# Edge attention in a two-network GNN: scores taken from keys that stay in PSUM, pair by pair

## Chip, cores and metric

The kernel runs on one core of one Trainium2 chip. The metric is the device time in microseconds (us); the median of three runs of the kernel before is 4628.77 us. Every time of a single instruction below comes from one profiled execution.

## What is computed

A three-layer graph network on 50000 nodes with 128 features is followed by a two-layer graph transformer with four heads. Only the transformer bears on the change. Cut to what matters:

```python
q = (x @ Wq + bq).reshape(n, HEADS, C)        # C = 32, HEADS = 4
k = (x @ Wk + bk).reshape(n, HEADS, C)
v = (x @ Wv + bv).reshape(n, HEADS, C)
e = (edge_attr @ We).reshape(-1, HEADS, C)    # one row per edge, 50000 edges
k_j = k[src] + e
v_j = v[src] + e
alpha = einsum('ehc,ehc->eh', q[dst], k_j) / sqrt(C)
# softmax of alpha over the edges of one dst, then out = sum(attn * v_j) + x @ Wskip
```

The edges are sorted by dst.

## The kernel before

The kernel is a chain of phases with a barrier of all engines behind each. `score_phase` (L1632) runs twice, once per transformer layer (`conv` 0 and 1), followed each time by `softmax_phase` (L2259 is its first arithmetic on VectorE). One call of `score_phase` works through 56 units (NU) of 7 edge columns (J) of 128 edges, so 392 columns. All is fp32.

For each unit of a call:

- **GpSimd (POOL)**, L1669: seven indirect DMAs, here called gathers, each bringing the 128 source rows of one column into H. H has six buffers (KB); before a buffer is filled again, the engine waits until TensorE has transposed it.
- **TensorE (PE)**: `transposes` (L1786) turns the seven columns into psA; ScalarE copies them to hsT (L1775); `products` (L1795 the bias, L1800 the weights) makes keys and values side by side in psB, in four banks. A bank holds a pair of columns (PAIRS: 2, 2, 2, 1), so 512 elements a partition, 256 in the last. A bank is written again only after VectorE has marked its last reading (semaphore `kv`). PE transposes unit k and then multiplies unit k - 1.
- **SyncE (SP)**: its DMA queue loads queries Q and edge embeddings E two units ahead, and stores the values to `vj` in DRAM (L1687).
- **VectorE (DVE)**: `fill` (L1719) makes seven predicated copies of 128 elements in Q, each after the one before, so that every edge has the query of its dst. `keys_and_values` (L1735) adds E to one bank of keys and values and writes both to the tile KV in SBUF. `scores` multiplies the keys of the whole unit with the queries (L1744, 896 elements), adds up by head (L1747) and scales into alpha (L1751).

The order on DVE is written by hand: one fill, then bank 0, fill, bank 1, fill, bank 2, fill, bank 3, three fills, `scores`. The fills are those of unit k, the banks and the scores those of unit k - 1. DVE instructions do not wait for each other unless the code says so: `own.wait()` waits for all that DVE itself has marked.

Lines of the profile that the text names: L1669 gather, L1719 fill, L1735 addition, L1744 product with the queries, L1747 and L1751 sums and scale, L1786 transposes, L1795 and L1800 products of PE, L1687 the store, L1698 the wait for its landing at the end of the phase.

Of the kernel before, what the change touches and what calls it, by code (L numbers as in the profile page):

```python
# [10 lines left out]
ALU = mybir.AluOpType  # L11
# [3 lines left out]
P = 128  # L15
J = 7
# [48 lines left out]
def fresh_semaphores(nc, st, names):  # L65
    assert len(names) <= len(st.pool), len(names)
    nc.gpsimd.sem_clear(range(st.pool[0].num, st.pool[-1].num + 1))
    nc.all_engine_barrier()
    return dict(zip(names, st.pool))


def edge_unit(table, u):

    return table.rearrange("(p t) d -> p (t d)", p=P)[:, u * J * table.shape[1]:(u + 1) * J * table.shape[1]]
# [1557 lines left out]
def score_phase(nc, st, conv, table, qe):  # L1632

    EC, NR, NU = st.EC, st.NR, st.NU
    KB, QB, VB, AHEAD = 6, 4, 3, 2
    names = (["fence", "step", "tp", "hs", "y", "kv", "fill", "kq", "red"]
             + [f"q{k}" for k in range(QB)] + [f"e{k}" for k in range(QB)] + [f"vs{k}" for k in range(VB)])
    s = fresh_semaphores(nc, st, names)
    q_in, e_in, v_st = ([s[f"{n}{k}"] for k in range(b)] for n, b in (("q", QB), ("e", QB), ("vs", VB)))
# [4 lines left out]
    unit = lambda v: NU - 1 - v  # L1644
    with ExitStack() as ctx:
        sb = lambda n, sh, d=F32: ctx.enter_context(nc.sbuf_tensor(f"{n}_{st.phase}", sh, d))
        H = sb("H", [P, KB, J, P])
        Q = sb("Q", [P, QB, J, P])
        E = sb("E", [P, QB, J, P])
        q_end = sb("q_end", [P, P])  # L1650
        hsT = sb("hsT", [P, 2, UW])
        KV = sb("KV", [P, VB, J, 2, P])
        prod = sb("prod", [P, 2, J, P])
        dots = sb("dots", [P, 2, J * HEADS])
        psA, psB = st.psA, st.psB
        block = ctx.enter_context(nc.Block())

        @block.gpsimd
        def _(pool):
            nc.gpsimd.indirect_dma_start(q_end[:, :], None, qe[:, :], bass.IndirectOffsetOnAxis(st.end_i[:, 0:1], 0)  # L1660
                                         ).then_inc(st.got.sem, 16)
            st.got.n += 16
            for v in range(NU):
                if v >= KB:
                    pool.wait_ge(s["tp"], 2 * (v - KB) + 2)
                pool.sem_inc(s["fence"], 1)
                for j in range(J):
                    t = unit(v) * J + j
                    nc.gpsimd.indirect_dma_start(H[:, v % KB, j, :], None, table[:, :],  # L1669
                                                 bass.IndirectOffsetOnAxis(st.gl_i[:, t:t + 1], 0)  # L1670
                                                 ).then_inc(rows_in[v % KB].sem, 16)
                    rows_in[v % KB].n += 16

        @block.sync
        def _(sp):
            def load(v):
                if v >= QB:
                    sp.wait_ge(s["kq"], v - QB + 1)
                    sp.wait_ge(s["fill"], v - QB + 2)
                sp.dma_start(Q[:, v % QB, :, :].rearrange("p j d -> p (j d)"), edge_unit(qe, unit(v))  # L1680
                             ).then_inc(q_in[v % QB], 16)
                sp.dma_start(E[:, v % QB, :, :].rearrange("p j d -> p (j d)"), edge_unit(st.e[conv], unit(v))
                             ).then_inc(e_in[v % QB], 16)

            def store(v):
                sp.wait_ge(s["kv"], 4 * v + 4)
                sp.dma_start(edge_unit(st.vj, unit(v)).rearrange("p (j d) -> p j d", d=P), KV[:, v % VB, :, 1, :]  # L1687
                             ).then_inc(v_st[v % VB], 16)

            for v in range(AHEAD):  # L1690
                load(v)
            for k in range(NU + 2):
                if k + AHEAD < NU:
                    load(k + AHEAD)
                if k >= 2:
                    store(k - 2)
            for k in range(VB):
                sp.wait_ge(v_st[k], 16 * len(range(k, NU, VB)))  # L1698

        @block.vector  # L1700
        def _(dve):
            own = Chain(dve, s["step"])

            def fill(v):

                u = unit(v)
                dve.wait_ge(q_in[v % QB], 16 * (v // QB + 1))
                if v == 0:
                    dve.wait_ge(st.got.sem, st.got.n)
                else:  # L1710
                    dve.wait_ge(s["fill"], v)
                before = None
                for j in range(J - 1, -1, -1):
                    t = u * J + j
                    after = q_end[:, :] if v == 0 and j == J - 1 else (
                        Q[:, v % QB, j + 1, :] if j < J - 1 else Q[:, (v - 1) % QB, 0, :])
                    if before is not None:
                        dve.wait_ge(s["step"], before)
                    ins = nc.vector.copy_predicated(Q[:, v % QB, j, :], st.goes_on_i[:, t:t + 1].broadcast_to([P, P]),  # L1719
                                                    after)  # L1720
                    if j:
                        own.mark(ins)
                        before = own.n
                    else:
                        ins.then_inc(s["fill"], 1)
                    yield

            def keys_and_values(v, b):
                lo, n = PAIRS[b]
                if b == 0:  # L1730
                    dve.wait_ge(e_in[v % QB], 16 * (v // QB + 1))
                    if v >= VB:
                        dve.wait_ge(v_st[v % VB], 16 * (v // VB))
                dve.wait_ge(s["y"], 4 * v + b + 1)
                nc.vector.tensor_tensor(KV[:, v % VB, lo:lo + n, :, :],  # L1735
                                        psB[:, b, 0:n * 2 * P].rearrange("p (j c d) -> p j c d", c=2, d=P),
                                        E[:, v % QB, lo:lo + n, :].unsqueeze(2).broadcast_to([P, n, 2, P]), ALU.add
                                        ).then_inc(s["kv"], 1)

            def scores(v):  # L1740
                u = unit(v)
                dve.wait_ge(s["kv"], 4 * v + 4)
                dve.wait_ge(s["fill"], v + 1)
                nc.vector.tensor_tensor(prod[:, v % 2, :, :], KV[:, v % VB, :, 0, :], Q[:, v % QB, :, :], ALU.mult  # L1744
                                        ).then_inc(s["kq"], 1)
                dve.wait_ge(s["kq"], v + 1)
                nc.vector.tensor_reduce(dots[:, v % 2, :], prod[:, v % 2, :, :].rearrange("p t (h c) -> p (t h) c",  # L1747
                                                                                         h=HEADS),
                                        AX.X, ALU.add).then_inc(s["red"], 1)
                dve.wait_ge(s["red"], v + 1)  # L1750
                own.mark(nc.vector.tensor_scalar(  # L1751
                    st.alpha[:, :, u * J:(u + 1) * J].rearrange("p h t -> p t h"),
                    dots[:, v % 2, :].rearrange("p (t h) -> p t h", h=HEADS), scale, None, ALU.mult))

            for k in range(NU + 1):
                cols = fill(k) if k < NU else iter(())
                next(cols, None)
                for b in range(len(PAIRS)):
                    if k >= 1:
                        keys_and_values(k - 1, b)  # L1760
                    next(cols, None)
                for _ in cols:
                    pass
                if k >= 1:
                    scores(k - 1)
            own.wait()
# [583 lines left out]
def build(nc, a, out):  # L2350
# [23 lines left out]
    with ExitStack() as ctx:  # L2374
# [49 lines left out]
        run(resid_phase)  # L2424
        run(resid_fix_phase)
        run(score_phase, 0, st.hx, st.q1e)
        run(softmax_phase)
        run(weighted_phase)
        run(conv_fix_phase, 0)
        run(score_phase, 1, st.c1, st.q2e)  # L2430
        run(softmax_phase)
        run(scatter_phase, out)
# [27 lines left out]
```

## Time and profile before

| | before |
|---|---|
| median of 3 runs | 4628.77 us (4626.77 to 4637.3) |
| the profiled execution | 4645.16 us, span 4643.4 us |
| DVE busy | 3349.2 us, 72% |
| PE busy | 3135.1 us, 68% |
| POOL busy | 2804.8 us, 60% |
| ACT busy | 2070.0 us, 45% |
| gathers of `score_phase`, first call | 2586.9 to 3092.1 us of the span |
| gathers of `score_phase`, second call | 3483.2 to 3991.6 us of the span |

The page of the profile lists busy time by engine, then the costliest groups of instructions. A row of a group reads: line, engine, operation, what it writes and reads, shape, count, busy time, mean ns of one, idle time of its engine just before it and what ended that. Shares over the whole span are averages over sixteen phases, so the two calls of `score_phase` have to be read by themselves.

### The profile page before, as it was taken

What the parts mean: (1) busy time and instruction counts of PE and PEld (TensorE: products, weight loads), DVE (VectorE), ACT (ScalarE), POOL (GpSimd) and SP (SyncE); (2) the same over time, 40 slices, a digit from 0 to 9 for tenths busy, and PEclk for the clock granted to TensorE, in tenths of its full rate; (3) what the DMA queues carried; (4) which work ended last, traced back from release to release, by engine and by line L of the source; (5) the groups of instructions that cost most, each with busy time, mean ns of one, the idle gap of its engine ahead of it and who ended that gap; (6) DMA issues with size and microseconds to landing.
All of it is one profiled execution on the core that took longest, in us unless ns stands there. A gap on an engine that the chain in (4) does not pass through costs nothing. (4 is left out here: it accounts for less than half of the span.)

```text
span 4643.4 us, 52239 instructions
## 1 busy us (share of the span) xinstructions
PE 3135.1 (68%) x13816; PEld 2068.1 (45%) x13816; DVE 3349.2 (72%) x7515; ACT 2070.0 (45%) x5449; POOL 2804.8 (60%) x2813
## 2 busy tenths in 40 slices
PE   7247776688882656637888588864767888466663
PEld 2035554466662444424545344443554444244431
DVE  9768887999983777747776376679975666765552
ACT  8147776677773777735666111102431111033331
POOL 0067775777725777657775677740007777257776
PEclk9679999899996666657777687776987777688886
DMA  4057776899974888859998566746976666387772
GB/s 149 24 169 255 251 258 216 249 299 299 295 240 160 298 297 297 281 196 341 353 347 334 165 199 203 208 139 229 374 294 188 205 195 208 92 305 248 242 242 74
DMA packets 609630, 1093.64 MB, mean 236 GB/s; under 512 B 144143, under 2 KB 348759, under 8 KB 608750
## 3 DMA queue, kind: packets, MB, share of 16 engines
q1 hardware_dynamic: 518422, 906.28, 57.9%
q0 software_dynamic: 90912, 184.01, 12.9%
q8 instruction: 112, 1.84, 0.2%
q14 instruction: 184, 1.51, 0.1%
HBM read 544.99 MB, written 583.13 MB: 243 GB/s over the span
## 5 line engine op out<-in xcount | busy, mean ns | idle before, releaser
L1800 PE MATMUL psB<-w,hsT 128*128 128x256 f32 x1568 | 570.6, 491 | 0.0
L2018 POOL DMA_INDIRECT out<-C,node_i x392 | 406.1, 1036 | 223.0 <-issue 114.2
L1775 ACT ACTIVATE hsT<-psA 128x512 f32<-128x512 f32 x224 | 114.8, 542 | 922.6 <-PE psA L1786 920.5
L1735 DVE TENSOR_TENSOR KV<-psB,E 128x512 f32<-128x512 f32 x448 | 277.7, 621 | 325.5 <-PE psB L1800 324.8
L912 POOL DMA_INDIRECT R<-t,src_i x392 | 389.5, 994 | 157.1 <-issue 121.1
L678 POOL DMA_INDIRECT R<-in_x,xidx_i x392 | 392.1, 1000 | 147.8 <-issue 119.3
L912 POOL DMA_INDIRECT R<-t,gl_i x392 | 397.0, 1013 | 122.8 <-issue 119.2
L1367 POOL DMA_INDIRECT R<-t,gl_i x392 | 395.1, 1008 | 123.0 <-issue 119.2
L1669 POOL DMA_INDIRECT H<-c,gl_i x392 | 389.1, 993 | 119.6 <-issue 118.6
L1669 POOL DMA_INDIRECT H<-hx,gl_i x392 | 385.9, 984 | 119.5 <-issue 119.5
L1800 PEld LDWEIGHTS psB<-w,hsT 128*128 128x128 f32 x1568 | 322.2, 231 | 147.9 <-issue 82.9
L1001 DVE SCALAR_TENSOR_TENSOR R<-R,cont 128x128 f32<-128x128 f32 x782 | 276.3, 353 | 141.2 <-DMA R<-t,gl_i 108.5
L1197 PE MATMUL psB<-w,hT 128*128 128x128 f32 x1568 | 314.7, 358 | 7.8 <-ACT hT L1102 7.8
L1545 PE MATMUL psB<-w,hT 128*128 128x256 f32 x784 | 299.7, 511 | 4.6 <-ACT hT L1501 4.6
L1786 PE MATMUL psA<-ident,H 128*128 128x128 f32 x784 | 148.7, 348 | 220.4 <-DMA H<-hx,gl_i 111.7
L1197 PEld LDWEIGHTS psB<-w,hT 128*128 128x128 f32 x1568 | 261.9, 251 | 70.9 <-issue 58.1
L1184 PE MATMUL psA<-ident,X 128*128 128x128 f32 x784 | 137.6, 327 | 199.8 <-ACT hT L1102 106.2
L849 PE MATMUL psB<-w,hT 128*128 128x128 f32 x1568 | 241.5, 296 | 0.0
L1719 DVE COPY_PREDICATED Q<-goes_on_i,Q 128x128 f32<-128x128 int32 x782 | 234.7, 300 | 8.4 <-issue 0.2
L1786 PEld LDWEIGHTS psA<-ident,H 128*128 128x128 f32 x784 | 122.4, 182 | 253.2 <-DMA H<-hx,gl_i 124.3
L1221 PE MATMUL psB<-we,eaT 128*128 128x256 f32 x784 | 231.2, 444 | 3.2 <-ACT eaT L1136 1.6
L2082 DVE TENSOR_TENSOR C<-psB,X 128x512 f32<-128x512 f32 x112 | 70.0, 625 | 220.3 <-DMA out<-C,node_i 203.1
(413 smaller groups left out, 7701.3 us busy)
## 6 DMA issues: line engine op xcount, KB each, us to landing
sums<-R SPq DMA_DIRECT2D x224, 448.0 KB, 5.3
t<-O SPq DMA_DIRECT2D x112, 448.0 KB, 3.5
edge_emb<-E SPq DMA_DIRECT2D x112, 448.0 KB, 4.5
E<-edge_emb SPq DMA_DIRECT2D x112, 448.0 KB
vj<-KV SPq DMA_DIRECT2D x112, 448.0 KB
V<-vj SPq DMA_DIRECT2D x112, 448.0 KB, 6.8
t<-O SPq DMA_DIRECT2D x56, 462.0 KB
xe<-R SPq DMA_DIRECT2D x56, 448.0 KB, 4.1
```

The lines of the kernel that those rows point to most:

```text
L678: nc.gpsimd.indirect_dma_start(R[:, u % ring, j, :], None, x[:, :], bass.IndirectOffsetOnAxis(st.xidx_i[:, t:t + 1], 0)).then_inc(rows_in[ ...
L849: ins = nc.tensor.matmul(bank[:, j * P:(j + 1) * P], hT[:, i % 2, (lo + j) * P:(lo + j + 1) * P], st.w[0][:, :], start=False, stop=(j == n ...
L912: nc.gpsimd.indirect_dma_start(R[:, u % GB, j, :], None, table[:, :], bass.IndirectOffsetOnAxis(index[:, t:t + 1], 0)).then_inc(rows_in[u ...
L1001: own.mark(nc.vector.scalar_tensor_tensor(row, before, st.cont[:, t:t + 1], row, ALU.mult, ALU.add))
L1197: ins = nc.tensor.matmul(bank[:, j * P:(j + 1) * P], hT[:, u % 2, (lo + j) * P:(lo + j + 1) * P], st.w[layer][:, :], start=False, stop=(j ...
L1367: nc.gpsimd.indirect_dma_start(R[:, u % GB, j, :], None, st.t2[:, :], bass.IndirectOffsetOnAxis(st.gl_i[:, t:t + 1], 0)).then_inc(rows_in[ ...
L1545: ins = nc.tensor.matmul(bank[:, j * 2 * P:(j + 1) * 2 * P], hT[:, u % 2, (lo + j) * P:(lo + j + 1) * P], st.w4[:, 0, 2 * P:4 * P], start= ...
L1669: nc.gpsimd.indirect_dma_start(H[:, v % KB, j, :], None, table[:, :], bass.IndirectOffsetOnAxis(st.gl_i[:, t:t + 1], 0)).then_inc(rows_in[ ...
L1735: nc.vector.tensor_tensor(KV[:, v % VB, lo:lo + n, :, :], psB[:, b, 0:n * 2 * P].rearrange("p (j c d) -> p j c d", c=2, d=P), E[:, v % QB, ...
L1786: ins = nc.tensor.transpose(psA[:, 2 * (v % 2) + h, j * P:(j + 1) * P], H[:, v % KB, lo + j, :], st.ident[:, :])
L1800: ins = nc.tensor.matmul(bank[:, j * 2 * P:(j + 1) * 2 * P], hsT[:, v % 2, (lo + j) * P:(lo + j + 1) * P], st.w4[:, conv, 0:2 * P], start= ...
L2018: nc.gpsimd.indirect_dma_start(out[:, :], bass.IndirectOffsetOnAxis(st.node_i[:, t:t + 1], 0), C[:, u % OB, j * P:(j + 1) * P], None, boun ...
```

## The change

In `score_phase`, the one addition per bank becomes three instructions. The first adds E to the keys in place: it reads and writes the bank in PSUM. The second adds E to the values and writes them to V in SBUF. Then DVE waits until both have finished, and the third multiplies the keys, read from PSUM, with the queries and writes the product to SBUF. It also frees the bank for PE. The product over the whole unit is gone, as is the SBUF copy of the keys. V holds values alone, so that a partition's part of a store is one run of 3584 bytes and no longer seven of 512.

```diff
-        KV = sb("KV", [P, VB, J, 2, P])
+        V = sb("V", [P, VB, J, P])
...
-                    sp.wait_ge(s["kq"], v - QB + 1)
+                    sp.wait_ge(s["kv"], 4 * (v - QB) + 4)
...
-                sp.dma_start(edge_unit(st.vj, unit(v)).rearrange("p (j d) -> p j d", d=P), KV[:, v % VB, :, 1, :]
+                sp.dma_start(edge_unit(st.vj, unit(v)), V[:, v % VB, :, :].rearrange("p j d -> p (j d)")
                              ).then_inc(v_st[v % VB], 16)
...
-                nc.vector.tensor_tensor(KV[:, v % VB, lo:lo + n, :, :],
-                                        psB[:, b, 0:n * 2 * P].rearrange("p (j c d) -> p j c d", c=2, d=P),
-                                        E[:, v % QB, lo:lo + n, :].unsqueeze(2).broadcast_to([P, n, 2, P]), ALU.add
-                                        ).then_inc(s["kv"], 1)
+                pair = psB[:, b, 0:n * 2 * P].rearrange("p (j c d) -> p j c d", c=2, d=P)
+                e = E[:, v % QB, lo:lo + n, :]
+                own.mark(nc.vector.tensor_tensor(pair[:, :, 0, :], pair[:, :, 0, :], e, ALU.add))
+                own.mark(nc.vector.tensor_tensor(V[:, v % VB, lo:lo + n, :], pair[:, :, 1, :], e, ALU.add))
+                dve.wait_ge(s["fill"], v + 1)
+                own.wait()
+                nc.vector.tensor_tensor(prod[:, v % 2, lo:lo + n, :], pair[:, :, 0, :], Q[:, v % QB, lo:lo + n, :],
+                                        ALU.mult).then_inc(s["kv"], 1)
...
             def scores(v):
                 u = unit(v)
                 dve.wait_ge(s["kv"], 4 * v + 4)
-                dve.wait_ge(s["fill"], v + 1)
-                nc.vector.tensor_tensor(prod[:, v % 2, :, :], KV[:, v % VB, :, 0, :], Q[:, v % QB, :, :], ALU.mult
-                                        ).then_inc(s["kq"], 1)
-                dve.wait_ge(s["kq"], v + 1)
```

On DVE, a unit in the middle of the phase stood so before, from its first bank to its scale (L1735 the addition, L1744 the product):

```order
L1735 TENSOR_TENSOR KV<-psB,E 128x512
L1719 COPY_PREDICATED Q<-goes_on_i,Q 128x128
L1735 TENSOR_TENSOR KV<-psB,E 128x512
L1719 COPY_PREDICATED Q<-goes_on_i,Q 128x128
L1735 TENSOR_TENSOR KV<-psB,E 128x512
L1719 COPY_PREDICATED Q<-goes_on_i,Q 128x128
L1735 TENSOR_TENSOR KV<-psB,E 128x256
L1719 COPY_PREDICATED Q<-goes_on_i,Q 128x128 x3
L1744 TENSOR_TENSOR prod<-KV,Q 128x896
L1747 TENSOR_REDUCE dots<-prod 128x28
L1751 TENSOR_SCALAR alpha<-dots 128x7x4
```

Now it stands so, shown from its third bank on (L1737 the keys in place, L1738 the values, L1741 the product by pairs):

```order
L1737 TENSOR_TENSOR psB<-psB,E 128x2x128
L1738 TENSOR_TENSOR V<-psB,E 128x256
L1741 TENSOR_TENSOR prod<-psB,Q 128x256
L1719 COPY_PREDICATED Q<-goes_on_i,Q 128x128
L1737 TENSOR_TENSOR psB<-psB,E 128x128
L1738 TENSOR_TENSOR V<-psB,E 128x128
L1741 TENSOR_TENSOR prod<-psB,Q 128x128
L1719 COPY_PREDICATED Q<-goes_on_i,Q 128x128 x3
L1747 TENSOR_REDUCE dots<-prod 128x28
L1751 TENSOR_SCALAR alpha<-dots 128x7x4
```

The product has moved from behind the last fills of the unit to behind each bank, ahead of the next fill. The last unit has no fills beside it. On DVE it ended so before:

```order
L1735 TENSOR_TENSOR KV<-psB,E 128x512 x3
L1735 TENSOR_TENSOR KV<-psB,E 128x256
L1744 TENSOR_TENSOR prod<-KV,Q 128x896
L1747 TENSOR_REDUCE dots<-prod 128x28
L1751 TENSOR_SCALAR alpha<-dots 128x7x4
```

Now its last two banks and what follows read:

```order
L1737 TENSOR_TENSOR psB<-psB,E 128x2x128
L1738 TENSOR_TENSOR V<-psB,E 128x256
L1741 TENSOR_TENSOR prod<-psB,Q 128x256
L1737 TENSOR_TENSOR psB<-psB,E 128x128
L1738 TENSOR_TENSOR V<-psB,E 128x128
L1741 TENSOR_TENSOR prod<-psB,Q 128x128
L1747 TENSOR_REDUCE dots<-prod 128x28
L1751 TENSOR_SCALAR alpha<-dots 128x7x4
```

The last store waits for the last L1741 there, where it waited for the last L1735. On PE, ACT and POOL nothing changes its place.

## Rows read from the trace of the kernel before

**Rows 1.** Page, part 5: the gathers of both calls, POOL (columns as above).

```profile
L1669 POOL DMA_INDIRECT H<-c,gl_i x392 | 389.1, 993 | 119.6 <-issue 118.6
L1669 POOL DMA_INDIRECT H<-hx,gl_i x392 | 385.9, 984 | 119.5 <-issue 119.5
```

**Rows 2.** Waits, 2600 to 3000 us: who waited for whom, us, times, longest.

```profile
PEld psA L1786 <- DMA H<-hx,gl_i: 85.6, 24, 5.5
...
PE psA L1786 <- DMA H<-hx,gl_i: 76.0, 24, 5.1
```

**Rows 3.** Source line L1669, the gathers: ns min/median/max, first and last start.

```profile
L1669 POOL DMA_INDIRECT H<-hx,gl_i x392: 940/944/1830, 2586.9 to 3091.1; - x196
L1669 POOL DMA_INDIRECT H<-c,gl_i x392: 940/944/1811, 3483.2 to 3990.6; - x196
```

**Rows 4.** Timeline: first and last long gather (start, us, what, idle before).

```profile
2642.05 1.08 DVE L1744 TENSOR_TENSOR prod<-KV,Q 128x896 f32<-128x896 f32 x1
2642.14 1.81 POOL L1669 DMA_INDIRECT H<-hx,gl_i  x1 [0.30 <-issue]
...
3980.89 1.08 DVE L1744 TENSOR_TENSOR prod<-KV,Q 128x896 f32<-128x896 f32 x1
3981.48 1.32 POOL L1669 DMA_INDIRECT H<-c,gl_i  x1 [0.30 <-issue]
```

**Rows 5.** Timeline, 2802 to 2807 us: DVE and POOL in one unit.

```profile
2803.35 0.69 DVE L1735 TENSOR_TENSOR KV<-psB,E 128x512 f32<-128x512 f32 x1
2803.48 0.94 POOL L1669 DMA_INDIRECT H<-hx,gl_i  x1 [0.30 <-issue]
2803.95 0.29 DVE L1719 COPY_PREDICATED Q<-goes_on_i,Q 128x128 f32<-128x128 int32 x1
...
2804.97 0.41 DVE L1735 TENSOR_TENSOR KV<-psB,E 128x256 f32<-128x256 f32 x1
2805.31 1.00 DVE L1719 COPY_PREDICATED Q<-goes_on_i,Q 128x128 f32<-128x128 int32 x3
2805.98 0.94 POOL L1669 DMA_INDIRECT H<-hx,gl_i  x1 [0.30 <-issue]
2806.22 1.08 DVE L1744 TENSOR_TENSOR prod<-KV,Q 128x896 f32<-128x896 f32 x1
```

**Rows 6.** Timeline, 2785 us: a gather that starts behind the start of a fill.

```profile
2785.69 0.29 DVE L1719 COPY_PREDICATED Q<-goes_on_i,Q 128x128 f32<-128x128 int32 x1
2785.71 1.08 POOL L1669 DMA_INDIRECT H<-hx,gl_i  x1 [0.30 <-issue]
```

**Rows 7.** Groups by form: additions of 256 and 128 elements from PSUM.

```profile
L1735 DVE TENSOR_TENSOR KV<-psB,E 128x256 f32<-128x256 f32 x112 | 47.0, 420 | 8.6 <-PE psB L1800 8.6
...
L2204 DVE TENSOR_TENSOR X<-head,psA 128x128 f32<-128x128 f32 x2 | 0.6, 287 | 64.5 <-DMA row<-c,fix_self 49.5 <-DMA row<-sk1e,fix_self 15.0
```

**Rows 8.** Groups by form: ScalarE writing PSUM in place (another phase).

```profile
L1121 ACT ACTIVATE psB<-psB,inv_e 128x128 f32<-128x128 f32 x392 | 105.6, 352 | 1.8
```

**Rows 9.** Timeline of DVE: products of two units that follow without a wait.

```profile
3097.98 1.08 DVE L1744 TENSOR_TENSOR prod<-KV,Q 128x896 f32<-128x896 f32 x1
...
3104.13 1.08 DVE L1744 TENSOR_TENSOR prod<-KV,Q 128x896 f32<-128x896 f32 x1
```

**Rows 10.** Timeline of PE: starts of a slow pass and of the next.

```profile
2807.88 1.76 PE L1786 MATMUL psA<-ident,H 128*128 128x128 f32 x7 [3.66 <-DMA H<-hx,gl_i]
...
2817.60 0.93 PE L1786 MATMUL psA<-ident,H 128*128 128x128 f32 x7
```

**Rows 11.** Timeline of PE: a fast pass, and the next bias product.

```profile
3096.15 0.93 PE L1786 MATMUL psA<-ident,H 128*128 128x128 f32 x7
...
3101.98 0.39 PE L1795 MATMUL psB<-bias,ones 3*128 3x512 bf16 x1
```

**Rows 12.** Timeline, the end of the first call and the start of softmax.

```profile
3106.48 2.22 DVE L1735 TENSOR_TENSOR KV<-psB,E 128x512 f32<-128x512 f32 x4
...
3113.14 0.36 DVE L2259 TENSOR_SCALAR pen_in<-in_first 128x392 f32<-128x392 f32 x1 [1.96 <-PEq L68]
```

**Rows 13.** Waits of SP's queue, 2590 to 3115 us.

```profile
SPq L1687 <- DVE KV L1735: 27.8, 5, 11.0
SPq L1698 <- DMA vj<-KV: 2.6, 1, 2.6
```

More of the change, by code:

```diff
@@ L1635, in score_phase @@
     KB, QB, VB, AHEAD = 6, 4, 3, 2
-    names = (["fence", "step", "tp", "hs", "y", "kv", "fill", "kq", "red"]
+    names = (["fence", "step", "tp", "hs", "y", "kv", "fill", "red"]
              + [f"q{k}" for k in range(QB)] + [f"e{k}" for k in range(QB)] + [f"vs{k}" for k in range(VB)])
```

## The prediction

> **What bounds the kernel now.** The change touches only the two calls of the score phase, so I read those stretches and not the shares of the whole span. First the groups of the page: 392 gathers a call, busy 385.9 and 389.1 us, and the only idle time ahead of them is "issue", 119.5 and 118.6 us, about 0.30 us each [rows 1]. Busy and issue add up to 505.4 and 508.7 us, and from the first to the last gather a call takes just that [rows 3]. So POOL issues one gather behind another with no wait, apart from 1.0 us in the second call. Then the waits: PE waits for gathered rows, 76.0 us in 400 [rows 2]. PE is behind the gathers, and DVE behind PE. A unit takes seven gathers, so (505.4 + 508.7) / 112 = 9.05 us.
>
> Next, what the others need for a unit. DVE: two units that follow without a wait are 6.15 us apart [rows 9]. PE: a pass at low clock takes 9.72 us from transposes to transposes [rows 10], one at high clock 5.83 us [rows 11]. They take turns: PE falls behind in a slow pass, finds the next unit landed, and catches up in a fast one. One of each makes 15.55 us against 18.1 us for two units of gathers. POOL sets the pace of both calls.
>
> Last, whether a gather must take what it takes. The median is 944 ns, the longest 1830 [rows 3]. At 784 x 0.944 = 740.1 us against 775.0 busy [rows 1], 34.9 us are excess. Taking the timeline of both calls apart, 45 gathers are longer than 1.1 us and sum to 73.4 us, an excess of 73.4 - 42.5 = **30.9 us**. Every one of the 45 starts during an L1744, the product of KV and Q; the first and the last stand in [rows 4]. They end at a fixed distance from its end: the product ends at 2642.05 + 1.08 = 2643.13 and the gather at 2643.95, 0.82 later; the last one at 3982.80, 0.83 after 3981.97. So a gather needs something near its start that the product holds until it ends. A gather that starts 0.24 us before the product goes through in 0.94 [rows 5]. Fills do the same on a small scale: a gather 0.02 us behind a fill's start takes 1.08 [rows 6]. Additions do not: 119 gathers start well inside an L1735, like the one at 2803.48 [rows 5], and all take 0.94 or 0.95. Product and fill read two operands from SBUF; the addition reads one from PSUM, one from SBUF.
>
> **The change, part by part.** *The product over the unit goes.* With its 112 instances the 45 long gathers lose their cause: POOL saves 30.9 us, all on the path, as PE waits for the gathers. The other 4.0 us (34.9 - 30.9) are mostly those behind fills, which stay. I take no change there; by their new places they could fall to 0 or rise by 6, about what chance gives.
>
> *The product by pairs and the values' addition.* Both read one operand from PSUM and one from SBUF and write SBUF, the form of L1735, so I charge no hold of a gather.
>
> *The keys' addition in place.* No row of before shows DVE writing PSUM. As for a hold, the nearest below is L1735, none; above it is the product, which holds to its end. Were that so for the new one, a gather could be held by up to 0.42 - 0.12 = 0.30 us; the chance mean is 0.30 x 0.30 / 2 / 1.25 = 0.036 us for 256 elements, 0.01 for 128, so 336 x 0.036 + 112 x 0.01 = 13 us. A gain has no row. I take 0, since both of its operands have the places of L1735's. As for its duration, the nearest are 0.42 us for 256 elements and 0.29 for 128 from PSUM to SBUF [rows 7]; ScalarE in place takes 0.35 for 128 [rows 8], 0.06 above, so up to 0.3 us a unit more. I take 0.42 and 0.29.
>
> *DVE's cycle.* Before, a fill starts 0.60 us after an L1735 of 512 elements and 0.34 after one of 256 [rows 5], so 256 elements are 0.26 us of issue and 128 are 0.13: 0.21 us for one of 128. Now a full bank has keys 0.34, values 0.42 plus 0.03 for the wait, product 0.34, in sum 1.13 against 0.60: +0.53. The last bank: 0.21 + 0.32 + 0.21 = 0.74 against 0.34: +0.40. The product goes: 1.08 + 0.03 = 1.11. Sum: 3 x 0.53 + 0.40 - 1.11 = +0.88, from 6.15 to 7.03 us a unit. POOL without the long gathers needs 9.05 - 30.9 / 112 = 8.77. So 1.74 us of cover remain and this costs nothing in the middle of a call. Behind the new wait are queued the product, the fills and the next banks; those who wait are PE for the bank and SP for the values. PE gets a bank back up to 0.5 us later in a slow pass. There it needs it only after its next transposes, which take 0.9 to 1.8 us, so it does not notice. If the cover were gone, each 0.1 us above 8.77 would cost 11 us.
>
> *The end of a call.* Here no gather covers DVE. The last store leaves when the last bank is done, and softmax follows: the last additions end at 3108.70, softmax starts on DVE at 3113.14 [rows 12], with 2.6 us of wait for the landing between [rows 13]. After the last slow pass DVE has two full units without a wait and then the last one. Up to the last bank: three products less, -3.33; two units' banks, 2 x 1.99 = +3.98; the last bank of the slow pass, +0.40; the last unit, whose banks follow without fills, 3 x 1.13 + 0.21 + 0.32 + 0.29 = 4.21 against 2.22, +1.99. Sum: **+3.0 us a call, 6.0 in all**. Between 0 (PE behind, DVE waiting) and 8.
>
> *SP.* Loads of Q and E waited for the product over the unit, now for the last bank: about 1 us earlier, two units ahead of use; nothing. The store has one run of 3584 bytes a partition in place of seven; its landing stands only at the end, where I take 0 of a possible -1 us a call.
>
> **A rule beside the row.** The gather at 2805.98 runs until 2806.92, and the product that starts at 2806.22 still takes its 1.08 us [rows 5]: whoever comes second is not always held. The Trainium skill, page "SBUF — State Buffer", section "SBUF: two separate sides", says that VectorE and GpSimd share a pair of ports under an exclusive lock for a whole instruction, taken by a VectorE instruction with two SBUF inputs against a GpSimd one that reads SBUF, and that the loser fully blocks. The trace agrees for a product that comes first, and disagrees for a gather that comes first. By the rule three products a call at the uncovered end would also have waited for gathers, 0.7 us at most, so the sum would be up to 4 us lower, 4600; by the row, it stays. The rule also lets instructions with one input in PSUM run free, whatever they write, which would make the hold by the keys' addition zero.
>
> **Rivals.** *A: the in-place addition holds gathers.* For: it is not in the trace. Against: its inputs are those of L1735. The gain falls by 13 us, with a few more for fills: 4628.8 - 30.9 + 13 + 6 = 4617.
>
> *B: the gathers' saving is given back.* The long ones may be only the visible part of something that PE or the ring H sets, and POOL would wait for buffers. For: POOL did wait 1.0 us in the second call [rows 1]. Against: PE has 15.55 us of work in 18.1. Then only the ends remain: 4628.8 + 6 = 4635, and about 4629 where the ends are covered.
>
> *C: slower, PE loses its fast passes.* Place: L1795, waiting for a bank that DVE frees later. A fast pass takes PE 5.83 us, and DVE at 7.03 us a unit cannot follow for long; if these gaps keep PE at the low clock, each unit takes 9.72 us. That decides as soon as fewer than 1 in 6 passes is fast (9.72 - 3.89 x share above 9.05). At worst 112 x (9.72 - 9.05) = 75 us, plus 6: 4710. For: DVE is closer to PE than before. Against: passes alternate, and DVE has the slow one to catch up.
>
> *D: slower, DVE becomes the bound.* Only if a unit needs over 9.05 us, so if the new instructions together take 2 us more than reckoned. No row speaks for it.
>
> **How the numbers follow.** -30.9 + 6.0 = -24.9 us. Against the profiled execution: 4645.2 - 24.9 = 4620.3. The median of the runs is 16.4 us below that execution, and the difference carries over: 4628.8 - 24.9 = **4604 us**. This case has 0.78; its own range is 4593 to 4617 (gain 34.9 with free ends; or fills +6, in-place longer and ends +8). A has 0.07, B 0.08, C 0.05, D 0.02. Range for 8 in 10: 4590 to 4626, which takes in the main case, A, and some spread between runs. About 0.2%, 9.3 us, is what a measurement of this kernel can tell from no change. Faster: 0.78 and half of A, 0.82. Same: the other half of A and most of B, 0.11. Slower: C and D, 0.07.
>
> **What would show it.** In the profile after: the gathers' median stays 944 ns, their maximum falls to about 1.1 us and their busy time by about 15 us a call; idle before them stays 0.30 us; a call's gathers span some 490 us. DVE units without a wait stand about 7.0 us apart. Softmax starts some 3 us later after the last gather. Gathers of 1.2 us that start in L1737 would show A; POOL waiting for PE, B; slow passes one after another, C. The forecast is wrong if long gathers are as many as before, or if they are gone and the calls are no shorter.

## The result, and the profile after

| | before | after |
|---|---|---|
| median of 9 runs | 4639.88 us (4626.77 to 4652.48) | 4620.79 us (4612.8 to 4625.07) |
| span of the profiled execution | 4643.4 us | 4611.1 us |
| DVE busy | 3349.2 us | 3421.4 us |
| POOL busy | 2804.8 us | 2769.8 us |

The ratio is 0.9953, with a 95% interval from 0.9939 to 0.9966: the change saves about 22 us, between 16 and 28. The ratio is formed from the single runs and is not the quotient of the two medians, which differ by 19.1 us. A repetition with its own runs of the kernel before gave 0.9957 (0.9944 to 0.9971). DVE does 72 us more work, and the kernel is faster.

The gathers of the score phase on the page of the kernel after, which answer to [rows 1]:

```profile
L1669 POOL DMA_INDIRECT H<-hx,gl_i x392 | 373.2, 952 | 119.5 <-issue 119.5
L1669 POOL DMA_INDIRECT H<-c,gl_i x392 | 372.4, 950 | 119.5 <-issue 119.5
```

By source line, which answers to [rows 3] (ns min/median/max, first and last start):

```profile
L1669 POOL DMA_INDIRECT H<-hx,gl_i x392: 940/944/1065, 2585.3 to 3076.7; - x196
L1669 POOL DMA_INDIRECT H<-c,gl_i x392: 940/944/1063, 3472.3 to 3962.9; - x196
```

Both calls are busy for 745.6 us where it was 775.0: 29.4 us less. Minimum, median and idle time are the same; only the maximum fell, from 1830 to 1065 ns. From first to last start a call took 504.2 and 507.4 us; it takes 491.4 and 490.6 now, 29.6 us less in sum. What POOL saves, this stretch saves.

Two units of DVE that follow without a wait, shown from the last bank of the one on (start, us, what), answer to [rows 5, 9]:

```profile
3082.29 0.29 DVE L1741 TENSOR_TENSOR prod<-psB,Q 128x128 f32<-128x128 f32 x1
3082.49 0.97 DVE L1719 COPY_PREDICATED Q<-goes_on_i,Q 128x128 f32<-128x128 int32 x3
3083.37 1.08 DVE L1747 TENSOR_REDUCE dots<-prod 128x28 f32<-128x896 f32 x1
3084.48 0.20 DVE L1751 TENSOR_SCALAR alpha<-dots 128x28 f32<-128x28 f32 x1
3084.58 0.29 DVE L1719 COPY_PREDICATED Q<-goes_on_i,Q 128x128 f32<-128x128 int32 x1
3084.78 0.42 DVE L1737 TENSOR_TENSOR psB<-psB,E 128x256 f32<-128x256 f32 x1
3085.11 0.41 DVE L1738 TENSOR_TENSOR V<-psB,E 128x256 f32<-128x256 f32 x1
3085.63 0.42 DVE L1741 TENSOR_TENSOR prod<-psB,Q 128x256 f32<-128x256 f32 x1
3085.97 0.30 DVE L1719 COPY_PREDICATED Q<-goes_on_i,Q 128x128 f32<-128x128 int32 x1
...
3090.62 1.08 DVE L1747 TENSOR_REDUCE dots<-prod 128x28 f32<-128x896 f32 x1
```

The sums by head (L1747) stand 3090.62 - 3083.37 = 7.25 us apart; before, a unit took 6.15. The keys' addition in place takes 0.42 us, as the form with SBUF as its target. From the values' addition to the product are 0.52 us.

A gather that starts 0.17 us after the start of a keys' addition in place, from the timeline of the kernel after:

```profile
2817.43 0.43 DVE L1737 TENSOR_TENSOR psB<-psB,E 128x256 f32<-128x256 f32 x1
...
2817.60 0.94 POOL L1669 DMA_INDIRECT H<-hx,gl_i  x1 [0.30 <-issue]
```

It takes its 0.94 us. "Well inside" means here and below: at least 0.05 us behind the start of the DVE instruction and at least 0.15 us ahead of its end. Over both calls 59 gathers start well inside an L1737, 74 inside an L1738 and 54 inside an L1741, and all of them take 0.94 or 0.95. The 69 that take 0.98 us or more all start during a fill.

Last, the end of the first call in the kernel after, which answers to [rows 12, 13]; the second row is softmax, the third is from the waits of SP's queue:

```profile
3096.00 0.29 DVE L1741 TENSOR_TENSOR prod<-psB,Q 128x128 f32<-128x128 f32 x1
...
3100.59 0.36 DVE L2259 TENSOR_SCALAR pen_in<-in_first 128x392 f32<-128x392 f32 x1 [2.94 <-PEq L68]
```

```profile
SPq L1698 <- DMA vj<-V: 2.1, 1, 2.1
```

From the start of the last gather to softmax it was 3113.1 - 3091.1 = 22.0 us and is 3100.6 - 3076.7 = 23.9; in the second call 18.7 and 21.1. The ends cost 4.3 us more. So the two calls together save 29.6 - 4.3 = 25.3 us in the profiled executions. The other 7 us between the spans lie in phases that the change doesn't touch: behind the start of the second softmax the kernel before took 634.1 us and the kernel after 627.1.

### The profile page after: what moved, and what is told of

Its sections match the earlier page's. It is cut to its first block and busy times, and to the rows that moved or that the text cites. A ratio compares the mean times of both kernels' runs of the same rounds, so it can differ in the third digit from the quotient of the medians.

```text
span 4611.1 us, 53359 instructions
## 1 busy us (share of the span) xinstructions
PE 3065.7 (66%) x13816; PEld 2030.8 (44%) x13816; DVE 3421.4 (74%) x8299; ACT 2069.5 (45%) x5449; POOL 2769.8 (60%) x2813
## 2 busy tenths in 40 slices
DMA packets 523623, 1093.71 MB, mean 237 GB/s; under 512 B 144143, under 2 KB 248407, under 8 KB 522734
## 5 line engine op out<-in xcount | busy, mean ns | idle before, releaser
L1800 PE MATMUL psB<-w,hsT 128*128 128x256 f32 x1568 | 555.0, 479 | 0.0
L1669 POOL DMA_INDIRECT H<-hx,gl_i x392 | 373.2, 952 | 119.5 <-issue 119.5
L1669 POOL DMA_INDIRECT H<-c,gl_i x392 | 372.4, 950 | 119.5 <-issue 119.5
L1001 DVE SCALAR_TENSOR_TENSOR R<-R,cont 128x128 f32<-128x128 f32 x782 | 276.3, 353 | 143.2 <-DMA R<-t,gl_i 108.5
L1197 PE MATMUL psB<-w,hT 128*128 128x128 f32 x1568 | 305.9, 350 | 8.2 <-ACT hT L1102 8.2
L1737 DVE TENSOR_TENSOR psB<-psB,E 128x256 f32<-128x256 f32 x448 | 176.3, 394 | 181.5 <-PE psB L1800 181.3
L1786 PE MATMUL psA<-ident,H 128*128 128x128 f32 x784 | 139.0, 331 | 218.9 <-DMA H<-hx,gl_i 109.8
L849 PE MATMUL psB<-w,hT 128*128 128x128 f32 x1568 | 238.6, 293 | 0.0
L1193 PE MATMUL psB<-bias,ones 3*128 3x512 bf16 x224 | 95.9, 428 | 200.5 <-DVE O L1028 200.4
L1436 DVE SCALAR_TENSOR_TENSOR R<-R,cont 128x128 f32<-128x128 f32 x391 | 138.1, 353 | 121.7 <-DMA R<-t,gl_i 107.6
```

The costliest lines, as they stand in the source:

```text
L849: ins = nc.tensor.matmul(bank[:, j * P:(j + 1) * P], hT[:, i % 2, (lo + j) * P:(lo + j + 1) * P], st.w[0][:, :], start=False, stop=(j == n ...
L1001: own.mark(nc.vector.scalar_tensor_tensor(row, before, st.cont[:, t:t + 1], row, ALU.mult, ALU.add))
L1197: ins = nc.tensor.matmul(bank[:, j * P:(j + 1) * P], hT[:, u % 2, (lo + j) * P:(lo + j + 1) * P], st.w[layer][:, :], start=False, stop=(j ...
L1737: own.mark(nc.vector.tensor_tensor(pair[:, :, 0, :], pair[:, :, 0, :], e, ALU.add))
L1800: ins = nc.tensor.matmul(bank[:, j * 2 * P:(j + 1) * 2 * P], hsT[:, v % 2, (lo + j) * P:(lo + j + 1) * P], st.w4[:, conv, 0:2 * P], start= ...
```

## Experiments

Two theories stood against each other. **Theory 1:** a gather is held when it starts inside a DVE instruction with two operands in SBUF, until that ends. **Theory 2:** the gain has another cause: the length or the place of the product, the number of DMA packets, or DVE's load in general. "Busy" and "call" in the tables are sums over both calls; "ends" is the time from the start of the last gather to softmax, also summed.

### Keys in SBUF, everything else as after the change

```diff
-                own.mark(nc.vector.tensor_tensor(pair[:, :, 0, :], pair[:, :, 0, :], e, ALU.add))
+                own.mark(nc.vector.tensor_tensor(K[:, v % 2, lo:lo + n, :], pair[:, :, 0, :], e, ALU.add))
...
-                nc.vector.tensor_tensor(prod[:, v % 2, lo:lo + n, :], pair[:, :, 0, :], Q[:, v % QB, lo:lo + n, :],
+                nc.vector.tensor_tensor(prod[:, v % 2, lo:lo + n, :], K[:, v % 2, lo:lo + n, :], Q[:, v % QB, lo:lo + n, :],
```

> The changed kernel, but the keys' addition writes to a tile in SBUF and the products by pairs read the keys from there. Same count, order and waits of instructions. Theory 1 (a gather is held by a DVE instruction with two SBUF operands): the 448 short products now hold gathers that start inside them, none above about 1.25 us, in sum some 13 us more than after the change; gathers busy about 759 us in both calls (745.6 after, 775.0 before), ratio to before about 0.998. Theory 2 (it is the length or the place of the product, not where its operands lie): gathers as after the change, ratio 0.995.

Measured: ratio 0.9975 (0.9963 to 0.9986). Its gathers, and one that starts 0.05 us behind a product (here L1742, the gather is L1670):

```profile
L1670 POOL DMA_INDIRECT H<-hx,gl_i x392 | 377.4, 963 | 119.5 <-issue 118.9 <-PE psA L1787 0.6
...
L1670 POOL DMA_INDIRECT H<-c,gl_i x392 | 376.4, 960 | 119.5 <-issue 119.5
```

```profile
2894.83 0.43 DVE L1742 TENSOR_TENSOR prod<-K,Q 128x256 f32<-128x256 f32 x1
2894.88 1.20 POOL L1670 DMA_INDIRECT H<-hx,gl_i  x1 [0.30 <-issue]
```

The gather ends at 2896.08, 0.82 us after the product's end at 2895.26. Busy is 753.8 us, 8.2 above the kernel after (13 were expected). 69 gathers start well inside a product and all 69 are lengthened, to 1.02 us or more; of the 54 in the kernel after it was none. Same instructions, same order, same waits: only the place of the keys differs. That separates the theories. The times of the whole kernel alone would not: the two intervals of the ratio just overlap (0.9963 to 0.9986 here, 0.9939 to 0.9966 after the change). The pieces alone, short as they are, keep most of the gain in the gathers, 21.2 of 29.4 us. The rest needs the operand in PSUM.

### The store's long runs alone

```diff
-        KV = sb("KV", [P, VB, J, 2, P])
+        KV = sb("KV", [P, VB, 2, J, P])
...
-                sp.dma_start(edge_unit(st.vj, unit(v)).rearrange("p (j d) -> p j d", d=P), KV[:, v % VB, :, 1, :]
+                sp.dma_start(edge_unit(st.vj, unit(v)), KV[:, v % VB, 1, :, :].rearrange("p j d -> p (j d)")
```

> The kernel before, with keys and values in separate halves of KV, so that the store has one run of 3584 bytes a partition as in the changed kernel; additions and product as before. Theory 1: some 45 long gathers stay, gathers busy about 775 us, ratio 1.000. Theory 2 (the smaller number of DMA packets gave the gain): ratio about 0.995 and gathers of 944 ns.

The additions and the product address the new layout too; their lines are left out above. Measured: ratio 1.0003 (0.9992 to 1.0014), busy 384.6 + 384.4 = 769.0 us, and the long gathers are there:

```profile
L1669 POOL DMA_INDIRECT H<-hx,gl_i x392: 941/947/1847, 2601.8 to 3104.5; - x196
L1669 POOL DMA_INDIRECT H<-c,gl_i x392: 941/947/1858, 3500.0 to 4003.0; - x196
```

The 86000 DMA packets fewer (523614 here and 523623 after the change, against 609630 before) are worth nothing that can be measured.

### One more instruction of 896 elements: two SBUF operands, or one

Both start from the changed kernel and add one instruction a unit ahead of the sum by head, whose result nobody reads. The first:

```diff
+                own.mark(nc.vector.tensor_tensor(spare[:, :, :], prod[:, v % 2, :, :], prod[:, v % 2, :, :], ALU.mult))
```

> The changed kernel with one more product of 896 elements a unit, prod times prod from SBUF into a spare tile, which nobody reads. DVE's cycle grows from 7.25 to about 8.36 us, still under the 8.77 us of the gathers. Theory 1: long gathers of up to 1.83 us come back, some 45 or more, 31 us or more in sum; with 3 x 1.1 us at each uncovered end +38 us against the changed kernel, ratio to before about 1.003. Theory 2 (gathers are not held by it): only the ends, +7 us, ratio 0.997.

The second:

```diff
+                own.mark(nc.vector.tensor_reduce(more[:, 0, :], prod[:, v % 2, :, :].rearrange("p t (h c) -> p (t h) c", h=HEADS), AX.X, ALU.add))
```

> The changed kernel with the sum by head done once more a unit into a spare tile: one operand, in SBUF, of the same 896 elements and 1.08 us as the product of e3. Theory 1: no gather above 1.1 us, gathers busy about 746 us, only the ends grow, 7 us, ratio to before about 0.997. Rival (any DVE work of that length costs the same, as DVE or its delay of PE sets the pace): the time of e3.

| | after | extra product | extra sum |
|---|---|---|---|
| ratio to before | 0.9953 | 1.0074 (1.006 to 1.0088) | 0.9969 (0.9959 to 0.998) |
| gathers busy | 745.6 us | 799.5 us | 745.5 us |
| call | 982.0 us | 1035.8 us | 981.9 us |
| ends | 45.0 us | 53.2 us | 53.0 us |

The kernel with the extra product, its groups by line and its timeline at one place (L1748 is the extra product):

```profile
L1670 POOL DMA_INDIRECT H<-hx,gl_i x392 | 399.9, 1020 | 119.5 <-issue 119.2 <-PE psA L1788 0.3
...
L1670 POOL DMA_INDIRECT H<-c,gl_i x392 | 399.6, 1019 | 119.5 <-issue 116.7 <-PE psA L1788 2.7
```

```profile
2803.74 1.08 DVE L1748 TENSOR_TENSOR spare<-prod 128x896 f32<-128x896 f32 x1
2803.89 1.75 POOL L1670 DMA_INDIRECT H<-hx,gl_i  x1 [0.30 <-issue]
```

The kernel with the extra sum, by source line, and a gather that starts 0.11 us behind the start of such a sum (L1748 is the extra sum):

```profile
L1670 POOL DMA_INDIRECT H<-hx,gl_i x392: 940/944/1052, 2581.2 to 3071.9; - x196
L1670 POOL DMA_INDIRECT H<-c,gl_i x392: 940/944/1071, 3470.1 to 3961.3; - x196
```

```profile
2808.22 1.08 DVE L1748 TENSOR_REDUCE more<-prod 128x28 f32<-128x896 f32 x1
2808.33 0.94 POOL L1670 DMA_INDIRECT H<-hx,gl_i  x1 [0.30 <-issue]
```

Both take DVE 1.08 us a unit, and both lengthen the ends by 8 us. Only the one with two SBUF operands reaches the gathers: 89 of them start well inside it and all are lengthened, 56 us in sum by the timeline. 75 start well inside the extra sum, and none is. The two also differ in what they write, 896 elements and 28; but the additions of before write 512 elements into SBUF and hold no gather [rows 5], so writing alone is not the cause. I had expected some 31 us of holds, and the time came out at 1.0074 and not 1.003: how many gathers are held depends on where the instruction falls in their beat. In the kernel before 88 gathers start inside the product, but 37 of them in its last 0.13 us, and those are not lengthened; 48 start well inside it, and all of these are. In the kernel with the extra product 89 start well inside.

### Two more sums: when does DVE's cover end?

The edit is that of the extra sum, twice.

> The changed kernel with two more sums by head a unit into spare tiles (one operand, in SBUF, 1.08 us each). DVE's cycle becomes 7.25 + 2.22 = 9.47 us, over the 8.77 us of the gathers. Theory 1 (gathers set the pace until a unit takes DVE more than they take): DVE sets it now, 112 x 0.70 = 78 us and 13 us at the ends above the changed kernel, ratio to before about 1.015; gathers still about 746 us busy, but POOL waits for PE. Rival (extra sums always stay hidden, since PE's passes set the pace): 13 us at the ends, ratio 0.998.

Measured: ratio 1.0087 (1.0068 to 1.0106), so slower than before. Its median is 4667.68 us, 57 us (1.2%) above that of the changed kernel on the same chip. The gathers and the start of softmax (L2262 here):

```profile
L1670 POOL DMA_INDIRECT H<-hx,gl_i x392: 940/944/1066, 2570.8 to 3061.0; - x196
L1670 POOL DMA_INDIRECT H<-c,gl_i x392: 940/944/1064, 3485.8 to 3976.1; - x196
```

```profile
L2262 DVE TENSOR_SCALAR pen_in<-in_first x2: 365/366/366, 3115.3 to 4031.8; 128x392 f32<-128x392 f32 x2
```

The gathers take no longer, 980.5 us for both calls; the ends went from 45.0 to 110.0 us. A unit takes DVE 9.25 us (sums that wait for nothing of each other start 1.0 us apart, where I had reckoned 1.11), 0.5 more than the gathers, so DVE falls 27 us behind in a call. The ring of six units takes that up, POOL waits for PE only 2.7 us, and the whole lag is paid at the end. Theory 1 had the sign. A cycle of 8.25 us, with one extra sum, stayed hidden in the middle of a call, and one of 9.25 did not; that the border is the 8.77 us of the gathers fits with both, but no run stands closer to it. I had looked for the loss as waits of POOL, and reckoned the cycle 0.22 us a unit too large: 91 us in all, where 57 came.

### A shorter wait, and the changed kernel again

The product needs the keys alone:

```diff
+                keys = own.n
                 own.mark(nc.vector.tensor_tensor(V[:, v % VB, lo:lo + n, :], pair[:, :, 1, :], e, ALU.add))
                 dve.wait_ge(s["fill"], v + 1)
-                own.wait()
+                dve.wait_ge(s["step"], keys)
```

> The changed kernel, but the product by pairs waits for the keys' addition alone, not for the values' one too, which also is what the data need. Theory 1: the product starts 0.34 us after the values' addition in place of 0.52, DVE's cycle falls from 7.25 to about 6.55 us; in the middle of a call that is worth nothing, at the two ends 3 units each, 4 us in all; ratio to before about 0.9945. Rival (DVE's delay of PE costs time in the middle as well): 10 us or more below the changed kernel, 0.993.

> The changed kernel as it is, on the same chip as e5 and e6. Ratio to before 0.995; gathers busy about 746 us in both calls, none above 1.1 us, and the time from the last gather to softmax some 2 us longer a call than before.

Measured on the same chip, with a median of 4632.44 us for the kernel before:

| | changed kernel again | waits for the keys alone |
|---|---|---|
| median | 4610.34 us | 4605.16 us |
| ratio to before | 0.9957 (0.9944 to 0.9971) | 0.9945 (0.9931 to 0.9959) |
| gathers busy | 746.2 us | 744.5 us |
| call | 982.5 us | 980.9 us |
| ends | 49.8 us | 48.5 us |

The timeline of DVE with the shorter wait (L1737 keys, L1739 values, L1742 product, L1748 the sum by head):

```profile
2804.83 1.08 DVE L1748 TENSOR_REDUCE dots<-prod 128x28 f32<-128x896 f32 x1
...
2806.24 0.43 DVE L1737 TENSOR_TENSOR psB<-psB,E 128x256 f32<-128x256 f32 x1
2806.57 0.42 DVE L1739 TENSOR_TENSOR V<-psB,E 128x256 f32<-128x256 f32 x1
2806.90 0.42 DVE L1742 TENSOR_TENSOR prod<-psB,Q 128x256 f32<-128x256 f32 x1
2807.24 0.29 DVE L1719 COPY_PREDICATED Q<-goes_on_i,Q 128x128 f32<-128x128 int32 x1
...
2811.31 1.08 DVE L1748 TENSOR_REDUCE dots<-prod 128x28 f32<-128x896 f32 x1
```

The product starts 0.33 us after the values' addition, not 0.52, and a unit takes DVE 2811.31 - 2804.83 = 6.48 us. That is 0.77 us a unit, 86 us in all, of which 5 us of median arrive. It is the fastest kernel of this study and clearly faster than the one before; its interval overlaps that of the changed kernel, so that it beats this one isn't settled. The same kernel's ends differ by 5 us between its two profiled executions (45.0 and 49.8), more than the step's own effect on them.

## Why the prediction was right, point by point

**The direction and the size** held. The forecast was -24.9 us, a ratio of 0.9946, inside the measured interval. The predicted time, 4604 us, stood against a median of three runs of 4628.77 us; nine runs moved it to 4639.88, and the time after is 4620.79. That is inside the range, but 4 us above the range of the likeliest case (4593 to 4617). Most of this comes from the comparison's base: from 4639.88 the forecast would have been 4615.0, and 5.8 us are left. In the profiled executions the two calls save 25.3 us, close to the 24.9 forecast, and some of that closeness is luck: the gathers gave 1.5 us less than reckoned and the ends cost 1.7 us less.

**POOL sets the pace** was right: 29.4 us less busy, 29.6 us less from first to last gather.

**The product goes, 30.9 us.** The sum over gathers fell by 29.4: those above 1.1 us are all gone, and the excess over 944 ns is 745.6 - 740.1 = 5.5 us, where I had kept 4.0 for those behind fills.

**No hold by the additions and by the products by pairs** was right, and with it rival A fell: 59 gathers start well inside the in-place addition, none is lengthened. This was an inference from the places of the operands, and the run with the keys in SBUF shows for the product by pairs that it rests on them.

**DVE's cycle** was a term mis-sized: 7.25 us and not 7.03. I had put 0.03 us for the wait between the values' addition and the product, as between the product and the sums of before; it is 0.11 (3085.11 + 0.41 to 3085.63). Beside 8.77 us of gathers that costs nothing.

**The ends** were reckoned at +6.0 us; the profiled execution has +4.3, the repetition, against that same execution of before, +9.1. The mechanism is shown by the extra sum, which is otherwise hidden and lengthens the ends by 8 us. The size goes with where PE stands: before, the transposes of the last unit but one start 0.7 us ahead of the last gather in the first call, whose end takes 22.0 us, and 4.7 us ahead in the second, whose end takes 18.7. No run tests that this is the cause, and one trace of before could not give the size better than by some microseconds.

**Rival B** (the saving is given back) is excluded by the calls' length. **Rival C** (PE loses its fast passes) did not come: PE's weight loads at L1795 waited 21.6 us for DVE before and 15.5 after, and POOL never waited for PE. **Rival D** was shown to be real, but this change stays far from it, at 7.25 us: a cycle of 8.25 us costs only at the ends, and with 9.25 us the kernel is 0.9% slower than before.

**The rule beside the row.** What the Trainium skill, page "SBUF — State Buffer", section "SBUF: two separate sides", says of an instruction with two SBUF inputs was borne out, now by two experiments. The prediction took from [rows 5] that a gather that comes first does not delay the product. That holds for a gather 0.24 us ahead, and not for one that starts at the same time. From the timeline of the kernel before:

```profile
3589.74 1.15 DVE L1744 TENSOR_TENSOR prod<-KV,Q 128x896 f32<-128x896 f32 x1
3589.76 0.94 POOL L1669 DMA_INDIRECT H<-c,gl_i  x1 [0.30 <-issue]
```

Here the gather takes its 0.94 us and the product 1.15 in place of 1.08. In 11 of the 112 products of before a gather starts between 0.01 us ahead of the product and 0.03 us behind its start; all 11 take 1.11 to 1.15 us, and all 11 gathers 0.94 or 0.95. With the gather 0.05 us ahead or more the product takes 1.08 or 1.09. So both orders block, as the page has it, but the gather does so only for a short time near its start and not for its whole 0.94 us; there the measurement differs from the page. The prediction's estimate by the rule, three products a call waiting for gathers at the uncovered end and up to 4 us in all, has no ground in the trace: in the first call the last gather ends at 3092.1, and two of the three products start at 3097.98 and 3104.13 [rows 9].

## What to carry to other kernels

Where GpSimd issues indirect DMAs one behind another and the phase follows it, look at the spread of one gather and not at its mean alone: a median of 944 ns with a maximum of 1830 meant 31 us on the path. List what VectorE was doing when the long ones started; here every one began inside an instruction with two operands in SBUF. Leaving one operand in PSUM frees the gathers, and may cost VectorE more work, as long as its unit stays shorter than that of the gathers and the uncovered end is short.

## What the runs showed of the hardware that was not expected

- The hold is exact, and it is lopsided. A gather that starts well inside a VectorE tensor_tensor with two SBUF operands ends 0.81 to 0.83 us after that instruction's end, whether this is 0.43 us long or 1.08; one that starts in its last 0.12 us is not lengthened by it. A gather that starts together with the instruction lengthens it, by 0.03 to 0.07 us in the kernel before, and is not lengthened itself; 0.05 us ahead of it, neither is.
- VectorE adds in place in PSUM at the price of the same addition into SBUF: 427 ns (mean) for 256 elements, against 420 for the same addition with SBUF as its target in the run with the keys in SBUF.
- A slower VectorE does not show as a wait of the engine that sets the pace: with six buffers, 27 us of lag a call were taken up, but for 2.7 us of waits in both calls, and appeared at the phase's end only.
